# The end of the wide attention stage: the last group's value products split by queries into free PSUM banks, and the last two groups' projections scaled and summed by VectorE out of PSUM

## The chip, the cores and the metric

The kernel runs as one program on the 8 NeuronCores of one Trainium2 chip. Cores 0 to 3 are one die, cores 4 to 7 the other. Cores 0 to 3 work on the first batch element and cores 4 to 7 on the second; in the stage treated here each core computes the whole stage for its batch element, and no core waits for another. The time is device microseconds (us) of the slowest core.

## What is computed

The reference is a transformer of four layers, each with an attention and a feed-forward part, on x of shape (2, 1024, 128). The change lies in the attention of layer 1, the third of eight stages, called the wide attention. Per batch element it has 1024 tokens, 8 heads of 64 features, full softmax:

```python
qk = (x @ W_qk + b_qk).reshape(b, s, H, D_HEAD, 2)      # x is layer-normed; H = 8, D_HEAD = 64
q, k = qk[..., 0], qk[..., 1]
v = (x @ W_v + b_v).reshape(b, s, H, D_HEAD)
sim = jnp.einsum('bihd,bjhd->bhij', q, k) * D_HEAD ** -0.5
attn = jax.nn.softmax(sim, axis=-1)
o = jnp.einsum('bhij,bjhd->bihd', attn, v).reshape(b, s, 512)
y = _layernorm(o @ W_out + b_out, ln_gamma, ln_beta)
return (y + x) * RSQRT2                                  # added to the residual outside
```

## The kernel before

`wide_attention` (from L886) computes everything up to `o @ W_out + b_out`. `layer_norm` (L139) called as "ln_post" and `add_normed` (L1212) follow it, each in a block of its own. A block begins when all engines have left the block before.

**Tiling.** `BATCH` is 1, so a core has 8 query tiles of 128 rows and 4 head pairs, 32 tiles in all: T = 8 * pair + query tile. Four consecutive tiles make a group (the code calls it a half; `qtile = 4`, `halves = 8`), numbered 0 to 7. For a tile and each of the two heads h of the pair: TensorE (PE) computes the scores against all 1024 keys into two PSUM banks (`scores`, L994); VectorE (DVE) takes the row maximum (`maxima`, L1180); ScalarE (ACT) takes the exponential with its row sum (`exponentials`, L1085); PE transposes the result into the banks `turn_ps` 5 and 6 (`turn`, L1011); DVE and ACT copy one bank each into `et` (L1185, L1090).

**Values and projection of a group.** When all four tiles of a group are in `et`, `attend(half, k)` (L1027) multiplies with the values, for each of 8 key tiles k and both heads, over the 512 queries of the group, into bank 7 (`u_ps`, head 0 in partitions 0 to 63, head 1 in 64 to 127). ACT copies the sums to `u` (`copy_u`, L1094). `out_proj(half, h)` (L1041) projects head h of the four query tiles into the same bank 7, ACT copies it out to `outs` (`copy_out`, L1100), then the second head goes the same way. GpSimd (POOL) multiplies both by the inverse row sums `rl` (L1146, two operations) and adds them to `y` (L1152, two operations). In the first groups `y` starts from the bias.

**Order.** The order is written out by hand. In the turn of tile T, PE runs scores(T+1, 0), turn(T, 0), scores(T+1, 1), two key tiles of `attend` of the group before, turn(T, 1); the projections of the group before that stand between. So the values of group g run during the tiles of group g+1. After the last tile there is nothing to run beside: PE does out_proj(6, 0), out_proj(6, 1), attend(7, 0 to 7), out_proj(7, 0), out_proj(7, 1), all through bank 7, each waiting for ACT's copy of what was there; ACT does copy_out(6, 0), copy_out(6, 1), copy_u(7), copy_out(7, 0), copy_out(7, 1); POOL scales and adds groups 6 and 7. DVE has nothing to do there after `invert(7)` (L1190). PSUM banks 0 to 4 hold scores until the last exponentials; banks 5 and 6 hold transposes.

Of the kernel before, what the change touches and what calls it, by code (L numbers as in the profile page):

```python
# [10 lines left out]
ALU = mybir.AluOpType  # L11
# [3 lines left out]
P = 128  # L15
# [3 lines left out]
TPB = SEQ // P  # L19
# [866 lines left out]
def wide_attention(nc, c, wqk, wv, bqk, bv, w_out, b_out, y, shift):  # L886
# [13 lines left out]
    with ExitStack() as ctx:  # L900
        def sem(what):
            return c.semaphore(f"wide_{what}")

        def sb(what, shape, dt=F32):
# [15 lines left out]
        et_dve, et_act, av_done, u_ready = sem("et_dve"), sem("et_act"), sem("av"), sem("u")  # L920
        rl_ready, out_done, out_copied, scaled, first_summed, summed = (
            sem(n) for n in ("rl", "out", "out_copied", "scaled", "first_summed", "summed"))
        block = ctx.enter_context(nc.Block())

        def place(T):
# [41 lines left out]
        @block.tensor  # L967
        def _(pe):
            def project(b, n):
                out = projection_ps(n)  # L970
                if n >= 2:
                    wait_projection_read(pe, b, n - 2)
                elif b:
                    pe.wait_ge(exp_ready, 2 * per_batch - 1 + n)
                for j in range(2):
                    if n < 2 * pairs:
                        mm = pe.matmul(out[:, j, :], wqk[:, n, :], c.xt[:, b * SEQ + j * BANK:b * SEQ + (j + 1) * BANK],
                                       start=True, stop=True)
                    else:
                        t = b * TPB + 2 * (n - 2 * pairs) + j  # L980
                        mm = pe.matmul(out[:, j, :], c.xt[:, t * P:(t + 1) * P], wv[:, :], start=True, stop=True)
                mm.then_inc(projected, 1)

            def scores(T, half):
                b, hp, t = place(T)
                if T % per_batch == 0 and half == 0:
                    for ready in (q_high, q_low, k_high, k_low, v_ready):
                        pe.wait_ge(ready, pairs)
                elif T % per_batch:
                    pe.wait_ge(exp_ready, 2 * T - 1 + half)  # L990
                for term, (of_q, of_k) in enumerate(((0, 0), (1, 0), (0, 1))):
                    for h in range(2):
                        rows = slice(dh * h, dh * h + dh)
                        mm = pe.matmul(score_bank(T, h, half), q_parts[of_q][rows, hp, t * P:(t + 1) * P],  # L994
                                       k_parts[of_k][rows, hp, half * BANK:(half + 1) * BANK],
                                       start=term == 0, stop=term == 2)
                if half:
                    mm.then_inc(scored, 1)

            def turn(T, h):  # L1000
                pe.wait_ge(exp_ready, 2 * T + h + 1)

                if T or h:
                    pe.wait_ge(et_act, 2 * T + h)
                    pe.wait_ge(et_dve, 2 * T + h)
                swap = swapped(T, h)
                for k in range(TPB):
                    at = k % TPC * P
                    for j in range(2):
                        rows = slice(dh * j, dh * j + dh)  # L1010
                        mm = pe.transpose(turn_ps[j][:, k * dh:(k + 1) * dh], e[h][rows, k // TPC ^ swap, at:at + P],  # L1011
                                          c.ident[rows, dh * j:dh * j + dh])
                mm.then_inc(turned, 1)

            def attend(half, k):

                if half < 0:
                    return
                b, hp, _ = place(half * qtile)
                if k == 0:  # L1020
                    pe.wait_ge(et_dve, 2 * qtile * (half + 1))
                    pe.wait_ge(et_act, 2 * qtile * (half + 1))
                    if half:
                        pe.wait_ge(out_copied, 2 * half)
                for h in range(2):
                    at = (2 * hp + h) * dh
                    mm = pe.matmul(u_ps[dh * h:dh * h + dh, :], v[:, b * TPB + k, at:at + dh], et[half % 2][:, h, k, :],  # L1027
                                   start=(k == 0), stop=(k == TPB - 1))
                if k == TPB - 1:
                    mm.then_inc(av_done, 1)  # L1030

            def out_proj(half, h):

                if half < 0:
                    return
                _, hp, _ = place(half * qtile)
                pe.wait_ge(u_ready, half + 1)
                wait_from(pe, out_copied, 2 * half + h)
                rows = slice(dh * h, dh * h + dh)
                for t in range(qtile):  # L1040
                    mm = pe.matmul(u_ps[:, t * P:(t + 1) * P], u[half % 2][rows, t * P:(t + 1) * P], w_out[rows, hp, :],  # L1041
                                   start=True, stop=True)
                mm.then_inc(out_done, 1)

            for n in range(projections):
                project(0, n)
            for half in range(2):
                scores(0, half)
            for T in range(tiles):
                last_half, k = T // qtile - 1, T % qtile * 2  # L1050
                if T + 1 < tiles:
                    scores(T + 1, 0)
                if k == 0:
                    out_proj(last_half - 1, 0)
                turn(T, 0)
                if k == 0:
                    out_proj(last_half - 1, 1)
                if T + 1 < tiles:
                    scores(T + 1, 1)
                attend(last_half, k)  # L1060
                attend(last_half, k + 1)
                turn(T, 1)
            for h in range(2):
                out_proj(halves - 2, h)
            for k in range(TPB):
                attend(halves - 1, k)
            for h in range(2):
                out_proj(halves - 1, h)

        @block.scalar  # L1070
        def _(act):
# [24 lines left out]
            def copy_out(half, h):  # L1096
                act.wait_ge(out_done, 2 * half + h + 1)
                if half >= 2:
                    act.wait_ge(summed, half - 1)
                act.copy(outs[half % 2][h][:, :, :].rearrange("p t d -> p (t d)"), u_ps).then_inc(out_copied, 1)  # L1100
# [8 lines left out]
            for T in range(tiles):  # L1109
# [10 lines left out]
                copy_turned(T, 1)  # L1120
                if T + 1 < tiles:
                    exponentials(T + 1, 1)
            for h in range(2):
                copy_out(halves - 2, h)
            copy_u(halves - 1)
            for h in range(2):
                copy_out(halves - 1, h)

        @block.gpsimd
        def _(pool):  # L1130
            for p in range(pairs):
                pool.wait_ge(q_high, p + 1)
                take_low(pool, halves_of(q_parts[1], p), q_full[p], halves_of(q_parts[0], p)).then_inc(q_low, 1)
            pool.tensor_tensor(c.xn[:, :, :], c.xn[:, :, :], shift[:, :].unsqueeze(1).to_broadcast([P, TILES, D]), ALU.add)
            for half in range(halves):
                hp, tile = y_tiles(half)
                pool.wait_ge(out_copied, 2 * half + 2)
                pool.wait_ge(rl_ready, half + 1)
                if half >= 2:
                    pool.wait_ge(summed, half - 1)  # L1140
                every = [P, qtile, D]
                here = y[:, tile:tile + qtile, :]
                tiles_of = slice(half * qtile, (half + 1) * qtile)
                for h in range(2):
                    out = outs[half % 2][h][:, :, :]
                    pool.tensor_tensor(out, out, rl[:, tiles_of, h:h + 1].to_broadcast(every), ALU.mult).then_inc(scaled, 1)  # L1146
                for h in range(2):
                    pool.wait_ge(scaled, 2 * half + h + 1)
                    if h:
                        pool.wait_ge(first_summed, half + 1)  # L1150
                    before = here if hp or h else b_out[:, :].unsqueeze(1).to_broadcast(every)
                    pool.tensor_tensor(here, outs[half % 2][h][:, :, :], before, ALU.add).then_inc(  # L1152
                        summed if h else first_summed, 1)

        @block.vector
        def _(dve):
# [45 lines left out]
            for T in range(tiles):  # L1202
                copy_turned(T, 0)
                if T + 1 < tiles:
                    for h in range(2):
                        maxima(T + 1, h)
                copy_turned(T, 1)
                if T % qtile == qtile - 1:
                    invert(T // qtile)


def add_normed(nc, c, y, gain):  # L1212
# [1886 lines left out]
```

## Time and profile before

| what | us |
|---|---|
| runs shown | 989.69 (median of 3), 988.56 to 1006.24 |
| the profiled execution | 996.27 |
| its span, on core 2, the slowest | 994.5 |
| spans of the eight cores in it | 979.1 to 994.5 |
| the wide attention's last tile to the first instruction of "ln_post", core 2 | 358.35 to 383.62 |

All positions in time are microseconds from the start of a core's span. A row of the timeline merges neighbouring instructions of one kind: start, busy time, engine, line, operation, tile written and tiles read, how many (xN), and in brackets the idle time of the engine just before with what ended it. PE is the matmul side of TensorE, PEld its weight loads. An f32 matmul of the source shows as two instructions. "PEq" is PE's sequencer; waits on it here are the start of a block.

### The profile page before, as it was taken

To read this page: it belongs to the slowest core of one execution; us is meant where nothing else is said; L and a number is where in the kernel's file an instruction comes from. 1 tells how busy PE (TensorE), PEld (TensorE's weight loads), DVE (VectorE), ACT (ScalarE), POOL (GpSimd) and SP (SyncE) were. 2 spreads that over 40 slices of the span, in tenths; PEclk is the share of its full clock that TensorE was granted. 3 is DMA by queue.
4 is the path that set the end of the run, shared out by engine and by line. 5 is a ranking of instruction groups with operands and counts; after the bars stand their busy time and mean duration, and the time that the engine had idled before them with its cause. 6 is when DMAs were issued, how large, how long until landed. Compare 5 with 4: busy or idle time off the path is not lost. (4 is left out here: it accounts for less than half of the span.)

```text
span 994.5 us, 17904 instructions; the slowest of 8 cores (979.1 to 994.5 us)
## 1 busy us (share of the span) xinstructions
PE 731.2 (74%) x7135; PEld 440.2 (44%) x7135; DVE 637.7 (64%) x1320; ACT 471.5 (47%) x872; POOL 103.3 (10%) x101
## 2 busy tenths in 40 slices
PE   2745485799999981699862548797988974876858
PEld 1523333555555541588740013344444453641338
DVE  5889646555556635798753999887861016546738
ACT  3433232556666642333261018888789932121552
POOL 0000022001112221222020000000000001100004
PEclk9957776588889996699975559999999976665989
DMA  2000010000000000400047100000000002026100
GB/s 63 1 0 1 8 53 1 1 2 1 2 1 2 1 1 1 136 2 1 3 135 184 23 1 1 1 2 3 1 3 2 3 2 88 19 71 173 45 2 7
DMA packets 21008, 25.93 MB, mean 26 GB/s; under 512 B 3243, under 2 KB 16573, under 8 KB 20798
## 3 DMA queue, kind: packets, MB, share of 16 engines
q1 hardware_dynamic: 20926, 24.79, 8.8%
q8 instruction: 57, 0.93, 0.4%
q14 instruction: 25, 0.20, 0.1%
HBM read 18.76 MB, written 5.24 MB: 24 GB/s over the span
## 5 line engine op out<-in xcount | busy, mean ns | idle before, releaser
L2656 DVE TENSOR_REDUCE blm_tops<-psum 128x16 f32<-128x1024 f32 x128 | 148.2, 1217 | 16.8 <-PE psum L2421 16.1
L2576 ACT ACTIVATE blm_e<-psum 128x512 f32<-128x512 f32 x256 | 137.4, 628 | 16.8 <-PE psum L2447 16.2
L1085 ACT ACTIVATE wide_e<-psum,wide_minus_top 128x1024 f32<-128x1024 f32 x64 | 71.6, 1119 | 70.7 <-DVE wide_minus_top L1180 70.7
L2421 PE MATMUL psum<-blk_k_stack,blk_q_stack 64*128 64x512 bf16 x256 | 60.4, 473 | 45.3 <-DVE blm_tops L2656 26.5
L1180 DVE TENSOR_REDUCE wide_minus_top<-psum 128x1 f32<-128x1024 f32 x64 | 75.4, 1219 | 26.6 <-PE psum L994 26.6
L1185 DVE COPY wide_et<-psum 128x512 f32<-128x512 f32 x64 | 44.2, 691 | 53.9 <-PE psum L1011 53.9
L2462 PE MATMUL psum<-blm_e,blk_v 128*32 128x256 f32 x1024 | 70.5, 391 | 1.3 <-ACT blm_e L2576 0.4
L1027 PE MATMUL psum<-wide_et,wide_v 128*64 128x512 f32 x256 | 70.7, 682 | 0.9 <-ACT wide_outs L1100 0.8
L2447 PE MATMUL psum<-blk_q_stack,blk_k_stack 64*128 64x256 bf16 x512 | 55.7, 282 | 12.7 <-ACT blk_ut L2597 9.3
L1011 PEld LDWEIGHTS psum<-identity,wide_e 64*128 64x128 f32 x1024 | 44.5, 152 | 37.9 <-issue 34.7
L266 PE MATMUL psum<-identity,x_norm 128*128 128x128 f32 x50 | 14.8, 449 | 61.4 <-DVE x_norm L204 61.4
L1011 PE MATMUL psum<-identity,wide_e 64*128 64x64 f32 x1024 | 51.5, 245 | 1.3 <-DVE wide_et L1185 0.9
L994 PE MATMUL psum<-wide_k_high,wide_q_high 64*128 64x512 f32 x128 | 38.5, 559 | 17.9 <-ACT wide_e L1085 12.1
L446 ACT ACTIVATE moe_gated<-psum,moe_w 128x512 f32<-128x512 f32 x34 | 23.4, 689 | 51.6 <-PE psum L54 50.0
L2421 PEld LDWEIGHTS psum<-blk_k_stack,blk_q_stack 64*128 64x128 bf16 x256 | 13.3, 98 | 74.8 <-DVE blm_tops L2656 54.6
L407 PE MATMUL psum<-moe_w,moe_prod 128*128 128x128 f32 x336 | 45.3, 275 | 0.7 <-issue 0.4
L407 PEld LDWEIGHTS psum<-moe_w,moe_prod 128*128 128x128 f32 x336 | 43.8, 191 | 3.6 <-issue 1.0
L2597 ACT COPY blk_ut<-psum 128x512 f32<-128x512 f32 x64 | 39.4, 616 | 11.1 <-PE psum L2462 10.7
L2447 PEld LDWEIGHTS psum<-blk_q_stack,blk_k_stack 64*128 64x128 bf16 x512 | 19.1, 95 | 57.0 <-ACT blm_e L2576 32.7
L52 PE MATMUL psum<-moe_x_part,moe_w_part 128*128 128x512 f32 (+1 forms) x100 | 40.7, 407 | 4.5 <-DVE moe_w_part L41 4.2
L46 POOL TENSOR_TENSOR moe_w_part<-moe_w,moe_w_part 128x256 fp32r<-128x256 f32 x33 | 23.9, 728 | 190.2 <-DVE moe_w_part L41 190.2
L1090 ACT COPY wide_et<-psum 128x512 f32<-128x512 f32 x64 | 37.5, 587 | 12.4 <-PE psum L1011 12.0
(385 smaller groups left out, 1492.0 us busy)
## 6 DMA issues: line engine op xcount, KB each, us to landing
moe_w<-in_l1f_weights_dram SPq DMA_DIRECT2D x4, 774.0 KB, 9.6
moe_w<-in_l3f_weights_dram SPq DMA_DIRECT2D x4, 768.0 KB, 10.8
rows_blk<-blk_ut SPq DMA_DIRECT2D x4, 384.0 KB, 3.0
blk_l2a_consts<-in_l2a_consts_dram SPq DMA_DIRECT2D x1, 1089.0 KB, 5.7
rows_blk<-blk_ut SPq DMA_DIRECT2D x4, 256.0 KB, 3.2
blk_q_stack<-rows_blk SPq DMA_DIRECT2D x8, 128.0 KB, 2.8
blk_k_stack<-rows_blk SPq DMA_DIRECT2D x8, 128.0 KB, 2.9
rot_k_stack<-rows_rot SPq DMA_DIRECT2D x8, 128.0 KB, 2.6
```

Of the source, the lines that this page charges most:

```text
L52: pe.matmul(out, left_high, right_high, start=True, stop=False)
L407: mm = pe.matmul(y_ps[n % 2][:, j * P:(j + 1) * P], prod[n % (lag + 1)][:, j * P:(j + 1) * P], w[:, e, 2 * P:3 * P], start=True, stop=True)
L1011: mm = pe.transpose(turn_ps[j][:, k * dh:(k + 1) * dh], e[h][rows, k // TPC ^ swap, at:at + P], c.ident[rows, dh * j:dh * j + dh])
L1027: mm = pe.matmul(u_ps[dh * h:dh * h + dh, :], v[:, b * TPB + k, at:at + dh], et[half % 2][:, h, k, :], start=(k == 0), stop=(k == TPB - 1))
L1085: act.activation(e[h][:, :, :], score_ps(T, h), ACT.Exp, bias=minus_top[:, T, h:h + 1], accum_out=l[:, T, h:h + 1]).then_inc(exp_ready, 1)
L1180: dve.tensor_reduce(minus_top[:, T, h:h + 1], score_ps(T, h), AX.XY, ALU.max, negate=True).then_inc(top_ready, 1)
L1185: dve.tensor_copy(turned_to(T, h, 0), by_key_tile(turn_ps[0])).then_inc(et_dve, 1)
L2421: mm = pe.matmul(out[:, h, :], q_stack[rows_of(h), gp, t * P:(t + 1) * P], k_stack[rows_of(h), gp, lo:lo + BANK], start=True, stop=True)
L2447: mm = pe.matmul(out[h][:, at:at + 2 * P], k_stack[rows_of(h), gp, keys], q_stack[rows_of(h), gp, q], start=True, stop=inside)
L2462: mm = pe.matmul(av_ps[32 * j:32 * j + 32, h * 2 * P:(h + 1) * 2 * P], v_window(n, 2 * p + h, 4 * half + j), e[(16 * n + part) % 3][:, h, ...
L2576: act.activation(out, shared("exp", n, x, h), ACT.Exp, scale=SCALE).then_inc(exp_done, 1)
L2656: dve.tensor_reduce(tops[:, 2 * p:2 * p + 2, t, lo // BLK:(lo + BANK) // BLK], src.rearrange("p h (b j) -> p h b j", j=BLK), AX.X, ALU.max ...
```

## The change

It touches `wide_attention` only. With `later` = 6, `final` = 7, `few` = 2:

- The values of group 7 are computed in two rounds r of 256 queries (two query tiles) instead of one of 512: `attend_last(r, k)`. Round 0 goes to bank 0, round 1 to bank 3. The first half of round 0 (k = 0 to 3) stands in front of turn(31, 0), the second half behind turn(31, 1); round 1 follows in two halves between the projections.
- The projections of groups 6 and 7 go to banks of their own (`out_last`): group 6 to banks 7 and 5, the first two tiles of group 7 to banks 1 and 2, the last two to banks 4 and 6.
- ACT no longer copies these four projections out (`copy_out`), and copies group 7's `u` in two pieces of 256 queries.
- POOL's loop ends with group 5. DVE does the scaling and adding of groups 6 and 7: per query tile and head one `scalar_tensor_tensor` that reads PSUM, multiplies by `rl` and adds to `y`, 16 in all.

```diff
+        av_last, u_last, added = sem("av_last"), sem("u_last"), sem("added")
+        later, final, few = halves - 2, halves - 1, qtile // 2
+        last_u_ps = [c.bank(0), c.bank(3)]
+        last_out_ps = [[c.bank(1), c.bank(2)], [c.bank(4), c.bank(6)]]
...
+            def attend_last(r, k):
+
+                if k == 0:
+                    ready = 2 * (qtile * final + few * (r + 1))
+                    pe.wait_ge(et_dve, ready)
+                    pe.wait_ge(et_act, ready)
+                    pe.wait_ge(exp_ready, 2 * (tiles - 1 + r))
+                b, hp, _ = place(final * qtile)
+                cols = slice(r * few * P, (r + 1) * few * P)
+                for h in range(2):
+                    at = (2 * hp + h) * dh
+                    mm = pe.matmul(last_u_ps[r][dh * h:dh * h + dh, 0:few * P], v[:, b * TPB + k, at:at + dh],
+                                   et[final % 2][:, h, k, cols], start=(k == 0), stop=(k == TPB - 1))
+                if k == TPB - 1:
+                    mm.then_inc(av_last, 1)
+
+            def out_last(half, tiles_of, h, out):
+
+                _, hp, _ = place(half * qtile)
+                rows = slice(dh * h, dh * h + dh)
+                for i, t in enumerate(tiles_of):
+                    mm = pe.matmul(out[:, i * P:(i + 1) * P], u[half % 2][rows, t * P:(t + 1) * P], w_out[rows, hp, :],
+                                   start=True, stop=True)
+                mm.then_inc(out_done, 1)
...
                 if T + 1 < tiles:
                     scores(T + 1, 0)
+                else:
+                    for j in range(TPB // 2):
+                        attend_last(0, j)
...
                 turn(T, 1)
+            for k in range(TPB // 2, TPB):
+                attend_last(0, k)
+            pe.wait_ge(u_ready, later + 1)
+            out_last(later, range(qtile), 0, u_ps)
+            pe.wait_ge(et_dve, 2 * tiles)
+            pe.wait_ge(et_act, 2 * tiles)
+            out_last(later, range(qtile), 1, turn_ps[0])
+            for k in range(TPB // 2):
+                attend_last(1, k)
+            pe.wait_ge(u_last, 1)
             for h in range(2):
-                out_proj(halves - 2, h)
-            for k in range(TPB):
-                attend(halves - 1, k)
+                out_last(final, range(few), h, last_out_ps[0][h])
+            for k in range(TPB // 2, TPB):
+                attend_last(1, k)
+            pe.wait_ge(u_last, 2)
             for h in range(2):
-                out_proj(halves - 1, h)
+                out_last(final, range(few, qtile), h, last_out_ps[1][h])
...
-            for h in range(2):
-                copy_out(halves - 2, h)
-            copy_u(halves - 1)
-            for h in range(2):
-                copy_out(halves - 1, h)
+            for r in range(2):
+                act.wait_ge(av_last, r + 1)
+                act.copy(u[final % 2][:, r * few * P:(r + 1) * few * P], last_u_ps[r][:, 0:few * P]).then_inc(u_last, 1)
...
-            for half in range(halves):
+            for half in range(later):
                 hp, tile = y_tiles(half)
...
+            def add_heads(half, tiles_of, outs_of, done, so_far):
+
+                _, tile = y_tiles(half)
+                for h in range(2):
+                    dve.wait_ge(out_done, 2 * later + done + h + 1)
+                    for i, t in enumerate(tiles_of):
+                        if h:
+                            dve.wait_ge(added, so_far + i + 1)
+                        here = y[:, tile + t, :]
+                        dve.scalar_tensor_tensor(here, outs_of[h][:, i * P:(i + 1) * P], rl[:, half * qtile + t, h:h + 1],
+                                                 here, ALU.mult, ALU.add).then_inc(added, 1)
+
+            dve.wait_ge(rl_ready, halves)
+            dve.wait_ge(summed, later)
+            add_heads(later, range(qtile), [u_ps, turn_ps[0]], 0, 0)
+            add_heads(final, range(few), last_out_ps[0], 2, 2 * qtile)
+            add_heads(final, range(few, qtile), last_out_ps[1], 4, 2 * qtile + 2 * few)
```

## Rows read from the trace of the kernel before

**Rows 1.** Spans and mean granted TensorE clock of the cores.

```profile
core 2: 994.5 us, clock 0.812
core 3: 992.6 us, clock 0.813
core 4: 986.3 us, clock 0.830
```

**Rows 2.** Waits of core 2, 361 to 384 us: total us, times, longest.

```profile
DVE ln_stats L176 <- PEq L900: 21.2, 1, 21.2
```

**Rows 3.** Timeline of core 2: last tiles, tail, and the next two blocks.

```profile
346.28 2.71 POOL L1152 TENSOR_TENSOR x_norm_t<-wide_outs,x_norm_t 128x512 f32<-128x512 f32 x2
...
356.76 0.71 PE L1011 MATMUL psum<-identity,wide_e 64*128 64x64 f32 x16
...
358.35 0.71 PE L1011 MATMUL psum<-identity,wide_e 64*128 64x64 f32 x16 [0.88 <-DVE wide_et L1185]
358.99 1.94 PE L1027 MATMUL psum<-wide_et,wide_v 128*64 128x512 f32 x8
...
359.47 0.14 PEld L1027 LDWEIGHTS psum<-wide_et,wide_v 128*64 128x64 f32 x2 [0.29 <-issue]
...
360.86 0.71 PE L1011 MATMUL psum<-identity,wide_e 64*128 64x64 f32 x16
...
361.61 1.16 PE L1041 MATMUL psum<-wide_l1a_w_out,wide_u 64*128 64x128 f32 x8
...
363.54 1.13 PE L1041 MATMUL psum<-wide_l1a_w_out,wide_u 64*128 64x128 f32 x8 [0.77 <-ACT wide_outs L1100]
...
365.43 8.78 PE L1027 MATMUL psum<-wide_et,wide_v 128*64 128x512 f32 x32 [0.77 <-ACT wide_outs L1100]
...
374.25 0.59 ACT L1094 COPY wide_u<-psum 128x512 f32<-128x512 f32 x1 [8.96 <-PE psum L1027]
...
374.89 1.16 PE L1041 MATMUL psum<-wide_l1a_w_out,wide_u 64*128 64x128 f32 x8 [0.68 <-ACT wide_u L1094]
...
377.97 0.59 ACT L1100 COPY wide_outs<-psum 128x512 f32<-128x512 f32 x1 [1.31 <-PE psum L1041]
378.64 2.04 POOL L1146 TENSOR_TENSOR wide_outs<-wide_outs,wide_rl 128x512 f32<-128x512 f32 x2 [8.60 <-ACT wide_outs L1100]
380.64 2.66 POOL L1152 TENSOR_TENSOR x_norm_t<-wide_outs,x_norm_t 128x512 f32<-128x512 f32 x2
383.62 1.28 ACT L236 ACT_TABLE_LOAD   x1 [5.06 <-PEq L900]
...
393.60 0.33 SPq L2796 DMA_DIRECT2D moe_l1f_gate<-in_l1f_gate_dram  x1
```

**Rows 4.** Busy times by stretch, core 2, with the granted clock (PEclk).

```profile
356.70:361.60 4.90, 3.99 (x58) 2.23 (x56) 2.04 (x3) 3.53 (x7) 0.00 (x0) 1.00 0.00 0
361.60:365.40 3.80, 2.28 (x16) 1.93 (x17) 0.80 (x2) 1.76 (x3) 0.04 (x1) 1.00 0.00 0
365.40:369.00 3.60, 3.57 (x10) 1.44 (x12) 0.00 (x0) 0.00 (x0) 3.46 (x4) 0.56 0.02 5
369.00:374.25 5.25, 5.21 (x24) 1.73 (x20) 0.00 (x0) 0.00 (x0) 1.04 (x1) 0.98 0.00 0
...
409.00:413.10 4.10, 2.58 (x10) 1.56 (x11) 3.63 (x11) 1.15 (x2) 0.96 (x1) 0.50 0.08 28
413.10:416.00 2.90, 2.90 (x16) 2.19 (x15) 2.90 (x8) 1.97 (x2) 2.47 (x4) 0.91 0.00 0
```

**Rows 5.** Timeline of core 3: the same tail at the full clock.

```profile
363.91 7.09 PE L1027 MATMUL psum<-wide_et,wide_v 128*64 128x512 f32 x32 [0.77 <-ACT wide_outs L1100]
...
380.39 1.28 ACT L236 ACT_TABLE_LOAD   x1 [5.05 <-PEq L900]
```

**Rows 6.** Timeline of core 2 in a later attention stage: 256-column matmuls.

```profile
702.32 1.07 PE L2462 MATMUL psum<-blm_e,blk_v 128*32 128x256 f32 x16
703.32 0.11 PEld L2447 LDWEIGHTS psum<-blk_q_stack,blk_k_stack 64*128 64x128 bf16 x4 [0.41 <-issue]
```

**Rows 7.** Timeline of core 2, the mixture's last adds out of PSUM.

```profile
492.43 1.13 PE L407 MATMUL psum<-moe_w,moe_prod 128*128 128x128 f32 x8 [0.37 <-issue]
493.60 1.12 DVE L476 SCALAR_TENSOR_TENSOR x_res<-psum,moe_comb,x_res 128x128 f32<-128x128 f32 x4 [0.23 <-PE psum L407]
```

**Rows 8.** Groups of instructions by line and shape: an ACT copy of 256 columns.

```profile
L797 ACT COPY lin_tok<-psum 128x256 f32<-128x256 f32 x8 | 3.0, 371 | 5.2 <-PE psum L707 5.1
```

**Rows 9.** Timeline of core 5: the last group's value products.

```profile
348.79 9.69 PE L1027 MATMUL psum<-wide_et,wide_v 128*64 128x512 f32 x32 [0.77 <-ACT wide_outs L1100]
```

## The prediction

> **What bounds the kernel now.** The view of the cores comes first: each core runs alone, and the time is that of the slowest. In the profiled execution that is core 2 with 994.5 us, and core 3 is 1.9 behind it [rows 1]. I then looked only at the place that the change touches. The view of waits says how long VectorE does nothing there: 21.2 us, until the next block opens [rows 2]. The timeline says why [rows 3]. After the last tile everything goes through one PSUM bank: two projections, each followed by a ScalarE copy, then the 32 value-product instructions of the last group, a copy, two more projections with copies, and at the end 2.04 + 2.66 = 4.70 us of GpSimd with all other engines idle. The reader should see one engine at a time in it, from 361.6 to 383.62. The stretches with their granted clock show a second loss: PE was busy 2.28 of 3.80 us from 361.6 to 365.4, and behind that the clock was granted at 0.56 on average until 369, so for most of it at the lower level, 1.2 GHz, and the 32 instructions took 8.78 us on core 2 [rows 3, 4]. Core 3 kept the full clock and did them in 7.09 [rows 5].
>
> So the stage is bound in its last 25 us by a chain of dependent steps, and any microsecond cut there should come off the core's span, since nothing later has a fixed time: the loads of the next stage (SP at 393.60) are issued only after this stage [rows 3].
>
> **The change, step by step.** I lay out PE's new order on core 2, by distances from start to start, so that draining between two kinds of matmul is in the number. turn to attend is 358.35 to 358.99, 0.64; eight attend instructions to the next turn are 358.99 to 360.86, 1.87; turn to projection is 360.86 to 361.61, 0.75; the two projections were 1.16 and 1.13 [rows 3].
>
> The unknown price is half a round of `attend_last`: 4 key tiles, 2 heads, two instructions each, so 16 instructions of 256 columns where 8 of 512 took 1.87. The columns are the same in total. Nearest row: in a later stage 16 instructions of 256 columns, four column groups side by side, took 1.00 to the next load [rows 6], 0.25 per instruction of one column group; 512 columns cost 1.87 / 8 * 2 = 0.47 with two groups side by side. That is 0.53 for half the columns, close to half. Bounds: below, 16 instructions at 7.09 / 64 = 0.111, 1.77 [rows 5]; above, no gain beyond what the projection shows for a 128-column instruction, 1.16 / 8 = 0.145 [rows 3], times 16 = 2.32. I take 1.87, as the weight shape is the same and the columns are too.
>
> Path from turn(30, 1), which starts at 356.76 [rows 3]:
>
> - first half of round 0 can start at 356.76 + 0.64 = 357.40, in a gap where PE now idles 0.88 [rows 3]; what it waits for (tiles 28 and 29 copied, exponentials of tile 30) lies before that. It ends at 359.27.
> - turn(31, 0) 0.64, the last two key tiles of group 6 1.87, turn(31, 1) 0.75: 362.53. turn(31, 0) comes 0.92 later than now; queued behind it are the copies of that tile and group 6's `u`, which are needed only at 364.
> - second half of round 0, 1.87: 364.40. Group 6's copy of `u` (0.59) and the last copies of `et` run beside it.
> - both projections of group 6, into two banks with no copy between: 1.16 + 1.13 = 2.29: 366.69.
> - first half of round 1, 1.87: 368.56; ScalarE's copy of round 0 (0.37 for 256 columns [rows 8]) runs from 364.4 on, so the first two tiles' projections (8 instructions, 1.16) follow at once: 369.72.
> - second half of round 1, 1.94 to its end: 371.66. Then the only exposed copy: 0.04 before and 0.05 behind it as in [rows 3] around 374.25, and 0.37 [rows 8]: 372.12.
> - last projections 1.16: 373.28. VectorE starts 0.04 behind a matmul, and its instruction of just this form, 128x128 out of PSUM with a per-row factor, comes in fours of 1.12 us [rows 7]: 0.34 for the first, 0.26 for each further one, so 0.60 for the two of the last head: 373.92. The other 14 run beside PE; group 6's eight need 2.2 us and have until 372.
> - opening of the next block as now, 383.62 - 383.30 = 0.32 [rows 3]: 374.24.
>
> Removed with it: four copies (ScalarE), 4.70 us of GpSimd on the path, all waits on bank 7. GpSimd's group 5 ended at 348.99 [rows 3], so VectorE's wait for it costs nothing. The new first wait of `attend_last(1)` is on copies that ended before 364. VectorE's wait for `added` is on its own earlier instruction; if each cost a full drain, the two that stand last would add some 0.2.
>
> The gain on core 2 is 383.62 - 374.24 = 9.4 us. On core 3 the 32 instructions were 1.7 shorter, so it gains 7.7. Core 2 would end at 994.5 - 9.4 = 985.1, core 3 at 992.6 - 7.7 = 984.9, core 4 stays below, so the slowest core gains 9.4. Against the profiled execution's own 996.27 (span 994.5 and 1.8 around it) that is 986.9. That execution stands 6.6 above the median of the runs shown, 989.69; the tail is the same there, so I take the 9.4 off the median: **980.3 us**, 0.95% faster.
>
> **Rivals.**
>
> *Weight loads come out of hiding* (0.10). Half as many columns per matmul means twice as many weight loads, 64 for group 7 in place of 32. A load of this form takes 0.14 / 2 = 0.07 [rows 3]. If a load could not run beside a matmul, an instruction of 512 columns (7.09 / 32 = 0.222 [rows 5]) would be 0.07 of load and 0.152 of stream, one of 256 columns 0.146, half a round 2.33, and the four halves would add 4 * 0.46 = 1.8: 982.1. Against it: the load at 359.47 lies inside an unbroken run of matmuls, and [rows 6] give 0.53 for half the columns. For it: no row shows 64-column weights with 256 columns. The Trainium skill, TensorE: Matmul & The Clock Gate, section "Packing small matmuls — row/col tiling", says that a weight load overlaps running matmuls only when its row group differs; all these matmuls use all 128 rows, so by that rule the loads would be exposed and the time would be 982.1. The row at 359.47 speaks against the rule here, as far as modelled ends of matmuls can.
>
> *The clock falls during the new tail* (0.05, the one on the other side). Today the lower level came behind a stretch with PE busy 2.28 of 3.80 [rows 4]. The new order has PE work of 373.28 - 357.40 less the copy, 15.4 us, in one row. At 1.2 GHz all of it would take twice that, +15.4, which eats the 9.4 and ends at 995.7, slower than before; it decides once over 9.4 / 15.4 = 61% of that work runs at the lower level. Against it: the same mix of short matmuls and turns kept 1.00 from 356.7 to 361.6 with PE busy 3.99 of 4.90 [rows 4], and the new tail is denser.
>
> *The gain is handed back later* (0.05). The next stages start 9.4 earlier. PE's clock is at the lower level till 413 and rises there [rows 4]. If it rises one such stretch of 2.9 us later or earlier against the work, that is 1.5 us either way; a whole loss of the gain, 989.7, would need something with a fixed time behind, and the loads issued at 393.60 are not that [rows 3].
>
> *The change does not do what it says* (0.02): VectorE's sums end late. All 16 one after another without overlap are 16 * 0.34 = 5.4 us [rows 7]; even if they started only at 373.28 they would end at 378.7 and leave a gain of 4.6: 985.1.
>
> **The numbers.** The forecast as laid out has 0.78. Its own spread: the slowest core may be one that kept the clock (gain 7.7) or one that lost more of it; half a round between 1.77 and 2.32 is -0.4 to +1.8; the clock of the next stage is 1.5 either way; the base may be 988.56. Below: 980.3 - 0.4 - 1.5 - 1.1 - 0.9 (core 5 needed 9.69 for the 32 instructions [rows 9] where core 2 needed 8.78) = 976.4. Above: 980.3 + 1.7 + 1.8 + 1.5 = 985.3. I give 976 to 986, which holds the first and last rivals too. About 2% is what a measurement of this kernel can tell from no change, here 20 us; the whole tail from 361.6 to 383.62 is 22, so faster by over 2% would need nearly all of it, 0.01. Slower by over 2% needs the clock rival and more, 0.02. Within 2%: 0.97.
>
> **What would show it.** Right: no GpSimd after group 5; PE without a gap over 0.5 us from 357 to 373 and 1.00 granted throughout; each half round near 1.87; the distance from the start of turn(30, 1) to the first instruction of the next block down from 26.9 on core 2 to 17.5 on any core. Wrong: half rounds over 2.2 (loads), a granted clock near 0.5 in the tail, VectorE adds that follow the last projection by more than 0.7, or a gain in the tail that the span does not show.

## The result and the profile after

| | before | after |
|---|---|---|
| median of 12 runs each, us | 996.89 (985.35 to 1015.42) | 981.41 (976.92 to 996.04) |
| ratio, 95% interval | | 0.989 (0.9846 to 0.9933) |
| span of the slowest core in the profiled execution | 994.5 | 975.0 |
| start of turn(30, 1) to the first instruction of "ln_post", over the eight cores | 25.15 to 28.07 | 16.29 to 16.30 |

The change makes the kernel 1.1% faster, between 0.7% and 1.5%: clear of noise, and under 2%. The forecast was 980.3, 0.95% faster. The medians are over all twelve runs, while the ratio leaves out the slower ones, in which mostly the cores of one die were granted a lower clock; that is why it is not the quotient of the two medians, 0.984. Single executions of one kernel differ by more than the gain, so the last row of the table carries the argument. It is the length of the tail, the part that the change rewrote, read from the timeline of each core. After the change all eight cores agree in it within 0.01; before, they differ by 2.9, as six of them lost clock there and cores 3 and 7 did not. Where no core is named below, tails are ranges over the eight cores of one execution.

The 19.5 us between the two spans of core 2 are not all the change's. The tail of core 2 went from 26.86 to 16.29, 10.6 less. Its start moved from 356.76 to 340.98, 15.8 earlier, in code that did not change: over the first 340 us the granted clock was 0.80 on core 2 before and 0.88 after. Behind the tail, core 2 took 6.8 more (617.7 in place of 610.9 from "ln_post" to the end). Over all eight cores the median of that last stretch is 612.2 before and 612.8 after, so these two executions show no sign that the tail's gain is handed back; single cores lie 6 to 8 us apart in either. The tail's median over the cores fell by 10.3, from 26.6 to 16.3, and the interval of the ratio, some 7 to 15 us, holds that.

The timeline of core 2 after the change, PE, ACT and DVE lines of the tail; compare [rows 3]:

```profile
340.98 0.71 PE L1015 MATMUL psum<-identity,wide_e 64*128 64x64 f32 x16
341.62 1.95 PE L1060 MATMUL psum<-wide_et,wide_v 128*64 128x256 f32 x16
343.50 0.71 PE L1015 MATMUL psum<-identity,wide_e 64*128 64x64 f32 x16
344.14 1.94 PE L1031 MATMUL psum<-wide_et,wide_v 128*64 128x512 f32 x8
346.01 0.71 PE L1015 MATMUL psum<-identity,wide_e 64*128 64x64 f32 x16
...
346.65 1.95 PE L1060 MATMUL psum<-wide_et,wide_v 128*64 128x256 f32 x16
348.53 1.71 PE L1070 MATMUL psum<-wide_l1a_w_out,wide_u 64*128 64x128 f32 x16
...
350.17 1.95 PE L1060 MATMUL psum<-wide_et,wide_v 128*64 128x256 f32 x16
352.04 0.72 PE L1070 MATMUL psum<-wide_l1a_w_out,wide_u 64*128 64x128 f32 x8
352.69 1.95 PE L1060 MATMUL psum<-wide_et,wide_v 128*64 128x256 f32 x16
354.69 0.37 ACT L1168 COPY wide_u<-psum 128x256 f32<-128x256 f32 x1 [5.67 <-PE psum L1060]
355.11 0.72 PE L1070 MATMUL psum<-wide_l1a_w_out,wide_u 64*128 64x128 f32 x8 [0.47 <-ACT wide_u L1168]
355.86 1.13 DVE L1261 SCALAR_TENSOR_TENSOR x_norm_t<-psum,wide_rl,x_norm_t 128x128 f32<-128x128 f32 x4 [1.94 <-PE psum L1070]
357.27 1.28 ACT L236 ACT_TABLE_LOAD   x1 [2.21 <-PEq L900]
```

L1060 is `attend_last`, L1070 `out_last`, L1261 the new adds. PE has one gap, 0.47 for the copy at 354.69. GpSimd is gone from the tail. Three things differ from the forecast: the projections of group 6, 16 instructions, last 1.64 to the next matmul and not 2.29; those of group 7, 8 instructions each, last 0.65 (352.04 to 352.69) and 0.75 (355.11 to the first add) and not 1.16; and four adds stand behind the last projection, not two.

The stretches of core 2 after the change: the length, then PE's busy time, and the granted clock third from the end (compare [rows 4]):

```profile
346.60:350.20 3.60, 3.60 (x38) 2.61 (x34) 1.16 (x4) 1.07 (x3) 0.00 (x0) 1.00 0.02 5
350.20:355.90 5.70, 5.16 (x49) 3.14 (x48) 2.96 (x12) 0.37 (x1) 0.00 (x0) 1.00 0.00 0
```

But for the one gap PE is busy throughout, and the clock stays at its upper level, on all eight cores from turn(30, 1) to the last projection. Before, it fell around or behind the waiting projections on six of the eight.

### The profile page after: what moved, and what is told of

It is laid out like the page before. It is cut to its first block and busy times, and to the rows that moved or that the text cites. A ratio compares the mean times of both kernels' runs of the same rounds, so it can differ in the third digit from the quotient of the medians.

```text
span 975.0 us, 17967 instructions; the slowest of 8 cores (966.9 to 975.0 us)
## 1 busy us (share of the span) xinstructions
PE 718.4 (74%) x7167; PEld 436.6 (45%) x7167; DVE 642.9 (66%) x1336; ACT 467.5 (48%) x869; POOL 95.2 (10%) x93
## 5 line engine op out<-in xcount | busy, mean ns | idle before, releaser
L1015 PEld LDWEIGHTS psum<-identity,wide_e 64*128 64x128 f32 x1024 | 41.7, 145 | 31.6 <-issue 30.5
L1031 PE MATMUL psum<-wide_et,wide_v 128*64 128x512 f32 x224 | 54.4, 605 | 0.4
L998 PE MATMUL psum<-wide_k_high,wide_q_high 64*128 64x512 f32 x128 | 35.9, 524 | 21.2 <-ACT wide_e L1128 14.2
L1015 PE MATMUL psum<-identity,wide_e 64*128 64x64 f32 x1024 | 48.7, 234 | 0.0
L2521 PEld LDWEIGHTS psum<-blm_e,blk_v 128*32 128x32 f32 x1024 | 27.1, 110 | 30.1 <-ACT blm_e L2635 12.5
```

The costliest lines, as they stand in the source:

```text
L2521: mm = pe.matmul(av_ps[32 * j:32 * j + 32, h * 2 * P:(h + 1) * 2 * P], v_window(n, 2 * p + h, 4 * half + j), e[(16 * n + part) % 3][:, h, ...
```

## The experiments

Tails, from the start of turn(30, 1) to the first instruction of "ln_post":

| kernel | tail, us, eight cores | ratio to before (95%), or the time of one run, us |
|---|---|---|
| before | 25.15 to 28.07 | 1 |
| e1: split kept, sums by GpSimd | 20.57 to 20.59 | 0.9934 (0.991 to 0.9958) |
| e2: one round, sums by VectorE | 18.09 to 18.10 | 0.9922 (0.9895 to 0.995) |
| after: both | 16.29 to 16.30 | 0.989 (0.9846 to 0.9933) |
| e3: after without the early half round | 17.09 to 17.10 | 981.59, one run |
| e4: after, heads by turns | 15.74 | 978.40, one run |
| e5: e2 with PE's gaps put back | 22.89 to 23.89 | 991.74, one run |
| e6: e4 in three rounds | 15.70 to 15.71 | 0.989 (0.9845 to 0.9934) |

The intervals of e1, e2, after and e6 overlap, so the times don't rank these kernels; the tails do.

### e1: the split without VectorE's sums

`add_heads` is taken out, GpSimd's loop runs over all groups again, and ScalarE copies each projection out of its own bank:

```diff
...
+            copy_u_last(0)
+            copy_last(1, later, 0, slice(0, qtile), u_ps)
+            copy_last(2, later, 1, slice(0, qtile), turn_ps[0])
+            for h in range(2):
+                copy_last(3 + h, final, h, slice(0, few), last_out_ps[0][h][:, 0:few * P])
+            copy_u_last(1)
+            for h in range(2):
+                copy_last(5 + h, final, h, slice(few, qtile), last_out_ps[1][h][:, 0:few * P])
...
-            for half in range(later):
+            for half in range(halves):
...
```

> The changed kernel with one part undone: PE keeps the two rounds and the projections in banks of their own, but ScalarE copies the projections out and GpSimd scales and sums groups 6 and 7 as before. Measured by the distance from the start of turn(30, 1) to the first instruction of the next block, 26.9 us on core 2 before and 16.3 on every core after. Theory (both parts gain, and they share the GpSimd time at the end): PE ends as after, 14.85 behind turn(30, 1); then two ScalarE copies of 256 columns, 0.37 each, 4.70 us of GpSimd and 0.32: 20.6 to 20.8, so the sums by VectorE are worth 4.4 and the split 6.2 on a core like core 2. Rival (the sums hardly matter because GpSimd works on one half while PE does the other): under 18.5.

Measured: 20.57 to 20.59 on all eight cores. The timeline of core 2 at its end:

```profile
353.06 0.72 PE L1070 MATMUL psum<-wide_l1a_w_out,wide_u 64*128 64x128 f32 x8 [0.47 <-ACT wide_u L1174]
353.81 0.65 ACT L1170 COPY wide_outs<-psum 128x256 f32<-128x256 f32 x2 [0.80 <-PE psum L1070]
354.53 2.04 POOL L1202 TENSOR_TENSOR wide_outs<-wide_outs,wide_rl 128x512 f32<-128x512 f32 x2 [0.97 <-ACT wide_outs L1170]
356.53 2.66 POOL L1208 TENSOR_TENSOR x_norm_t<-wide_outs,x_norm_t 128x512 f32<-128x512 f32 x2
359.51 1.28 ACT L236 ACT_TABLE_LOAD   x1 [5.06 <-PEq L900]
```

The last two copies and the full 4.70 of GpSimd stand behind the last projection. VectorE's sums on top of the split are worth 20.58 - 16.30 = 4.3. The expected 20.6 to 20.8 is met within 0.03; the rival's 18.5 is not.

### e2: VectorE's sums without the split

Against the kernel after; `attend_last(k)` now takes all 512 queries into bank 0:

```diff
-                else:
-                    for j in range(TPB // 2):
-                        attend_last(0, j)
...
-            for k in range(TPB // 2, TPB):
-                attend_last(0, k)
...
             out_last(later, range(qtile), 1, turn_ps[0])
-            for k in range(TPB // 2):
-                attend_last(1, k)
+            for k in range(TPB):
+                attend_last(k)
             pe.wait_ge(u_last, 1)
             for h in range(2):
-                out_last(final, range(few), h, last_out_ps[0][h])
-            for k in range(TPB // 2, TPB):
-                attend_last(1, k)
-            pe.wait_ge(u_last, 2)
-            for h in range(2):
-                out_last(final, range(few, qtile), h, last_out_ps[1][h])
+                out_last(final, range(qtile), h, last_out_ps[0][h])
...
```

> The other part undone: the values of group 7 in one round of 512 queries after the last transposes, as before, but the projections in banks of their own and summed by VectorE. Theory: turn(31, 0) at 1.59, attend 2.23, turn(31, 1) 4.10, projections of group 6 from 4.75 for 1.64, 32 value instructions from 6.4 for 7.1, copy of u 0.68, projections 1.64, VectorE's last four adds 1.13 behind them and 0.32: 17.1 to 18.0 in all on every core. The granted clock, which fell before behind the copies between the projections, stays at the full level because PE no longer idles there, and the 32 instructions take 7.1 on all eight cores. Rival on the clock (the fall came from what ran long before, or by chance): six of eight cores still need 8.5 to 9.7, and the distance there is 18.5 to 20.5.

Measured: 18.09 to 18.10, just over the upper end. The 32 value instructions took 7.09 on each of the eight cores. The timeline of core 2:

```profile
345.63 1.90 PE L1066 MATMUL psum<-wide_l1a_w_out,wide_u 64*128 64x128 f32 x16
...
347.46 7.09 PE L1056 MATMUL psum<-wide_et,wide_v 128*64 128x512 f32 x32
354.60 0.59 ACT L1153 COPY wide_u<-psum 128x512 f32<-128x512 f32 x1 [8.38 <-PE psum L1056]
355.24 1.71 PE L1066 MATMUL psum<-wide_l1a_w_out,wide_u 64*128 64x128 f32 x16 [0.69 <-ACT wide_u L1153]
356.43 2.16 DVE L1246 SCALAR_TENSOR_TENSOR x_norm_t<-psum,wide_rl,x_norm_t 128x128 f32<-128x128 f32 x8 [7.33 <-PE psum L1066]
```

So the sums by VectorE are the larger part: taken out of the kernel after, they cost 4.3 (e1), and the split 1.8 (e2), of which 0.8 is the early half round (e3). On core 3, which kept the clock before, e2 takes 25.15 - 18.09 = 7.06 off, e1 4.57, both together 8.85. The two overlap by 2.8. Both keep the projections in banks of their own, where PE waits for no copy between them, so what that saves is counted in both: the projections of group 6 took 3.82 to the next matmul before [rows 3], 1.83 in e2 and 1.64 in e1. No run has the banks alone, so their share is not measured by itself.

### e3: no early half round

```diff
-                else:
-                    for j in range(TPB // 2):
-                        attend_last(0, j)
...
-            for k in range(TPB // 2, TPB):
+            for k in range(TPB):
                 attend_last(0, k)
```

> The changed kernel with the first half of round 0 moved from in front of turn(31, 0) to behind turn(31, 1). Theory: PE idles 0.9 in front of turn(31, 0) again, where it waits for VectorE's copy, and everything behind is later by that: 17.1 to 17.3 in place of 16.3. Rival (the gap was not on the path, since the copies and ScalarE set the pace): 16.3 as after.

Measured: 17.09 to 17.10, 0.80 more than after. PE on core 2:

```profile
341.88 0.71 PE L1015 MATMUL psum<-identity,wide_e 64*128 64x64 f32 x16
...
343.48 0.71 PE L1015 MATMUL psum<-identity,wide_e 64*128 64x64 f32 x16 [0.88 <-DVE wide_et L1223]
...
346.63 3.67 PE L1060 MATMUL psum<-wide_et,wide_v 128*64 128x256 f32 x32
...
350.23 1.71 PE L1070 MATMUL psum<-wide_l1a_w_out,wide_u 64*128 64x128 f32 x16
```

The 0.88 that PE waited in front of turn(31, 0) is back, as in [rows 3]. From start to start, turn(31, 0) comes 1.60 behind turn(30, 1), where 0.64 brought the early half round in the kernel after: 0.96. In exchange the 32 instructions in one piece take 3.60 to the next matmul, where two pieces took 1.88 each: 0.16 less. That leaves the 0.80. This step of the forecast was right: the half round fills a gap that is on the path.

### e4: the two heads by turns

```diff
-            def out_last(half, tiles_of, h, out):
+            def out_last(half, tiles_of, outs):
...
-                rows = slice(dh * h, dh * h + dh)
                 for i, t in enumerate(tiles_of):
-                    mm = pe.matmul(out[:, i * P:(i + 1) * P], u[half % 2][rows, t * P:(t + 1) * P], w_out[rows, hp, :],
...
+                    for h in range(2):
+                        rows = slice(dh * h, dh * h + dh)
+                        mm = pe.matmul(outs[h][:, i * P:(i + 1) * P], u[half % 2][rows, t * P:(t + 1) * P], w_out[rows, hp, :],
...
```

> The changed kernel with the two heads of each projection issued by turns, tile by tile, in place of head 0 first. In the trace after, the projections were cheaper than forecast: 0.65 for two tiles and both heads, where head 0 and head 1 start within 0.02 of each other, and 1.64 for four tiles, where head 1 starts 0.55 behind head 0. Theory (the two heads sit in different halves of the array's rows and run side by side whenever both are in PE's queue): the four tiles of group 6 take 1.1 in place of 1.64, the distance falls to 15.7 to 15.9. Rival (weight loads or the writes to PSUM set the pace, and the short time at two tiles has another reason): 1.6 as after, distance 16.3.

Measured: 15.74 on all eight cores, as expected. On core 2 the projections of group 6 and the matmuls behind them, the last copy of `u` and the start of "ln_post":

```profile
352.63 1.16 PE L1071 MATMUL psum<-wide_l1a_w_out,wide_u 64*128 64x128 f32 x16
...
353.73 1.95 PE L1060 MATMUL psum<-wide_et,wide_v 128*64 128x256 f32 x16
...
358.24 0.37 ACT L1167 COPY wide_u<-psum 128x256 f32<-128x256 f32 x1 [5.12 <-PE psum L1060]
...
360.83 1.28 ACT L236 ACT_TABLE_LOAD   x1 [2.21 <-PEq L900]
```

The same 16 instructions take 1.10 to the next matmul, where head 0 first took 1.64, and 1.16 from start to end, as long as 8 of one head alone in [rows 3]. The two heads read different halves of the array's rows and run side by side when they are issued by turns. e2's second pair of projections has no wait between the heads and also takes 1.71, so the order of issue is what costs, not a wait. The Trainium skill, TensorEngine Tiling (Array Packing), section "Tiling Modes", says that tiles of the array load weights and multiply independently; by that rule two heads in different row halves should cost as much as one, and this trace agrees where they go by turns, 1.16 for one or two, and not with head 0 first, 1.71.

### e5: the gaps put back

Against e2:

```diff
             out_last(later, range(qtile), 0, u_ps)
             pe.wait_ge(et_dve, 2 * tiles)
             pe.wait_ge(et_act, 2 * tiles)
-            out_last(later, range(qtile), 1, turn_ps[0])
+            pe.wait_ge(added, qtile)
+            out_last(later, range(qtile), 1, u_ps)
+            pe.wait_ge(added, 2 * qtile)
             for k in range(TPB):
                 attend_last(k)
...
-            add_heads(later, range(qtile), [u_ps, turn_ps[0]], 0, 0)
+            add_heads(later, range(qtile), [u_ps, u_ps], 0, 0)
```

> The kernel of e2 (one round, sums by VectorE) with PE's idle time around group 6's projections put back: both go through bank 7, the second waits for VectorE's four adds of the first, and the values of group 7 wait for the four adds of the second. Nothing else differs from e2, where all eight cores did the 32 value instructions in 7.09 at the full clock. Theory (the lower clock in the tail before came behind the stretch in which PE stood idle for each copy): the clock falls again on most cores, the 32 instructions take 8.5 to 9.7 there and the distance from turn(30, 1) to the next block is 18.1 + 1.9 for the two waits + 1.4 to 2.6 = 21.4 to 22.6 on those cores, 20.0 on the others. Rival (the clock had another cause): 7.1 and about 20.0 on all eight.

Measured: 22.89 to 23.89, and the 32 value instructions took 8.70 to 9.43 on all eight cores. Timeline of core 2:

```profile
349.61 1.16 PE L1066 MATMUL psum<-wide_l1a_w_out,wide_u 64*128 64x128 f32 x8
352.19 1.47 PE L1066 MATMUL psum<-wide_l1a_w_out,wide_u 64*128 64x128 f32 x8 [1.43 <-DVE x_norm_t L1248]
354.88 9.43 PE L1056 MATMUL psum<-wide_et,wide_v 128*64 128x512 f32 x32 [1.22 <-DVE x_norm_t L1248]
```

Stretches of core 2 in e5:

```profile
349.60:354.88 5.28, 2.63 (x16) 2.17 (x16) 3.06 (x10) 0.58 (x1) 0.00 (x0) 0.80 0.00 0
354.88:359.00 4.12, 4.12 (x10) 1.24 (x12) 0.00 (x0) 0.00 (x0) 0.00 (x0) 0.50 0.02 4
```

And in e2, core 2, where the same instructions follow without gaps:

```profile
345.60:347.50 1.90, 1.87 (x18) 1.75 (x18) 1.36 (x5) 0.59 (x1) 0.00 (x0) 1.00 0.00 0
347.50:354.60 7.10, 7.05 (x33) 2.16 (x32) 1.60 (x7) 0.00 (x1) 0.00 (x0) 1.00 0.01 2
```

PE runs the same instructions in the same order in both; what differs is the bank of one projection and PE's idle time around it, and with that the clock falls to 1.2 GHz on all eight cores. The bank alone is not the reason: in the kernel before everything went through bank 7, and cores 3 and 7 kept the clock. So idle time around the projections is enough to bring the lower clock, and e2 shows that without it no core falls. One step remains argued: the two gaps of e5 (1.43 and 1.22) are longer than those of the kernel before (0.77 each), which brought the lower clock on six cores of eight; why two kept it is open.

Three numbers of the expectation missed. The gaps cost 3.44 on core 2 (349.61 to 354.88, against 345.63 to 347.46), not 1.9: the gaps themselves are 2.65, the two heads can no longer run side by side (2.29 for 1.83), and the second projection already ran partly at the lower clock, 1.47. It did so on five cores; on cores 1, 4 and 6 it took 1.13. With that the tail came out above the expected 21.4 to 22.6. And no core kept the upper level.

### e6: three rounds

Against e4, with rounds of 2, 1 and 1 query tiles:

```diff
+        rounds = [range(0, 2), range(2, 3), range(3, 4)]
...
-            for k in range(TPB // 2):
+            for k in range(TPB):
                 attend_last(1, k)
             pe.wait_ge(u_last, 1)
-            out_last(final, range(few), last_out_ps[0])
-            for k in range(TPB // 2, TPB):
-                attend_last(1, k)
+            out_last(final, rounds[0], last_out_ps[0])
+            for k in range(TPB // 2):
+                attend_last(2, k)
             pe.wait_ge(u_last, 2)
-            out_last(final, range(few, qtile), last_out_ps[1])
+            out_last(final, rounds[1], last_out_ps[1])
+            for k in range(TPB // 2, TPB):
+                attend_last(2, k)
+            pe.wait_ge(u_last, 3)
+            pe.wait_ge(added, 2 * qtile)
+            out_last(final, rounds[2], last_out_ps[2])
...
```

> The kernel of e4 (heads by turns) with group 7's values in three rounds of 2, 1 and 1 query tiles, so that only one tile's copy, projections and adds stand behind the last value product. The last two rounds have 128 columns. Theory (cost goes with columns down to 128, loads stay hidden): half a round of 128 columns takes 0.94 to 1.05; behind the last value product 0.36 for the copy in place of 0.46, 0.37 for projections in place of 0.75, 0.6 for adds in place of 1.13, less some 0.3 for two more changes between kinds of matmul: distance 14.9 to 15.2 against 15.74 in e4. Rival (weight loads come out of hiding at 128 columns): half a round takes 1.5 or more, the distance is 16.5 to 18, and the split was right at 256 columns only.

Measured: 15.70 to 15.71, next to nothing under e4 and above the expected 14.9 to 15.2, and a ratio to before of 0.989 (0.9845 to 0.9934), which can't be told from after. Timeline of core 2:

```profile
348.58 1.16 PE L1074 MATMUL psum<-wide_l1a_w_out,wide_u 64*128 64x128 f32 x16
...
352.22 1.09 PE L1063 MATMUL psum<-wide_et,wide_v 128*64 128x128 f32 x16
...
353.24 0.49 PE L1074 MATMUL psum<-wide_l1a_w_out,wide_u 64*128 64x128 f32 x4
353.66 1.09 PE L1063 MATMUL psum<-wide_et,wide_v 128*64 128x128 f32 x16
...
354.80 0.27 ACT L1175 COPY wide_u<-psum 128x128 f32<-128x128 f32 x1 [2.85 <-PE psum L1063]
355.12 0.49 PE L1074 MATMUL psum<-wide_l1a_w_out,wide_u 64*128 64x128 f32 x4 [0.37 <-ACT wide_u L1175]
355.64 0.81 DVE L1269 SCALAR_TENSOR_TENSOR x_norm_t<-psum,wide_rl,x_norm_t 128x128 f32<-128x128 f32 x2 [1.07 <-PE psum L1074]
356.74 1.28 ACT L236 ACT_TABLE_LOAD   x1 [1.67 <-PEq L900]
```

Half a round of 128 columns takes 1.02 to the next matmul, as expected. Weight loads stay hidden there too: a load takes 0.137, two run side by side, and the 16 loads of a half round, one pair behind the other, would by themselves take 1.10. From the last copy of `u` to the next block it takes 1.94 where e4 takes 2.59, 0.65 less. But it takes 0.61 more ahead of it, from group 6's projections to that copy 6.22 in place of e4's 5.61: 0.42 for one more pair of projections (353.24 to 353.66), the rest for more changes between kinds of matmul. And the two adds take 0.81, not 0.60: the second head's add of the one tile has to wait for the first head's, and starts 0.46 behind it, where in after two tiles alternate.

No version stands out in time over the kernel after: e4 and e6 have tails 0.6 shorter, which is 0.06% of the kernel.

## Why the prediction held where it did, and where not

- **What bounded the tail, and that the gain reaches the span: right.** e1 to e4 move the tail by what the path says, within 0.1, the span's gain is in line with the tail's, and what follows the tail is as long as before as far as one execution each can tell.
- **Value products priced by their columns: right.** The forecast took 1.87 for half a round; 341.62 to 343.50 is 1.88 and 350.17 to 352.04 is 1.87. The rival of exposed weight loads, 1.8 dearer, fell at 256 columns and in e6 at 128. The 0.07 for a load in that rival is a share and not a length: the row at 359.47 is two loads side by side, of 0.137 each. Of the Trainium skill's sentence (TensorE: Matmul & The Clock Gate, "Packing small matmuls — row/col tiling") that a load overlaps matmuls only in another row group, this trace shows the contrary for these 64-column f32 weights over all 128 rows: half a round with twice the loads took no longer.
- **Projections: wrong, by 1.6.** The prediction put 1.16 + 1.13 for group 6 and 1.16 for each half of group 7, one head after the other, because every row of before had them apart, with a copy between. In one queue they run side by side: 1.64, 0.65 and 0.75, together 3.04 where 4.61 was forecast. e4 shows the reason, and that group 6 still takes 0.54 more with head 0 first than by turns.
- **The last adds: wrong, by 0.5 the other way.** The prediction counted the two adds of the last head, taking the first head's as done by then. With the heads side by side both become ready at once, and all four stand at the end: 1.13 for 0.60.
- **The clock: the rival fell, and the cause is now known.** The prediction took the cold stretch of before as a loss that ends with the gaps, and gave 0.05 to its lasting. The tail stayed at the upper level on every core, and e2 against e5 shows that PE's idle time around the projections brings the lower one. Why cores 3 and 7 kept it before, with the same gaps, is open.
- **The sum.** The path was forecast as 17.48 and measured 16.29: -1.6 for the projections, +0.5 for the adds, -0.1 for turn(31, 1) to the next matmul, 0.64 for 0.75. The forecast gain of 9.4 on core 2 became 10.6; on core 3 it was 8.85 for 7.7. That the time, 980.3 against 981.41, agrees more closely than the steps do is luck: the median of before came out 7.2 above the 989.69 that the gain was taken from, and the two medians differ by 15.5, not by 9.4, so two differences nearly cancel. The ratio, with its interval of 0.7% to 1.5%, is too wide to tell a gain of 9.4 from one of 10.6; the tail tells them apart.

## What to carry to other kernels

Where a stage ends, lay out its last dependent steps one by one and ask which engine is idle in each: here one PSUM bank and one slow adder made a chain of 25 us, and free banks plus an idle engine took 9 to 12 off it. When two matmul groups use different halves of the array's rows, issue them by turns, and price them side by side, not from rows in which a wait kept them apart. Look at the granted clock behind short idle gaps of TensorE: here gaps of 0.77 cost twice on six cores of eight, once themselves and once by the lower clock of the matmuls behind them, 8.48 to 9.69 for 7.09.

## What was not expected of the hardware

- With head 0 issued wholly ahead of head 1, 16 projection instructions took 1.64 to the next matmul; by turns, 1.10. With two tiles per head, 8 instructions, the order made no difference: 0.65 either way. What limits the former is not settled; that it is no wait between the heads follows from e2.
- Gaps of 1.43 and 1.22 us before and behind the second projection were enough for the lower clock on all eight cores (the 32 value instructions took 8.70 to 9.43 for 7.09).
- Two VectorE adds into the same tile, the second waiting on the first, take 0.81, with starts 0.46 apart; four adds into two tiles take 1.13, with starts 0.26 apart.
